# Two residual group-norm convolutions: statistics summed ahead of the add, and the row ends' pair computed with the ordinary weights and corrected

## The diff under test

The sums of `reduce_partials` are issued in the same round of the loop but ahead of its add, where they stood behind its two transposes. In layer 0, the first pair is computed with all others, with the ordinary weights over 512 columns; three products of 64 columns per row group, on a slot of `evens` that holds both end pixels of the rows, subtract what the ordinary weights took in wrongly. VectorE fills that slot with two copies and one small transpose for each image.

```diff
-TURNS = HALVES * ROUNDS + 1
+TURNS = HALVES * ROUNDS + 4
...
+def turned_by(p, f):
+
+    return TURNS * p + (TURNS if f == ROUNDS - 1 else HALVES * (f + 1) + 1)
...
-            def wrap_pair(t, side, i):
-                at, part = NTAP + 2 + t, slice(0, Q)
+            def wrap_pair(t):
                 for r in range(QUADS):
                     rows = slice(Q * r, Q * (r + 1))
-                    done = nc.tensor.matmul(ps_y[part, r, 0:HQ], w0[rows, at * Q:(at + 1) * Q],
-                                            N0[rows, side, i:i + HQ],
-                                            start=False, stop=False, skip_group_check=True)
-                if t == 1:
-                    for r in range(QUADS):
-                        rows = slice(Q * r, Q * (r + 1))
-                        done = nc.tensor.matmul(ps_y[part, r, 0:HQ], w0[rows, (NTAP + 1) * Q:(NTAP + 2) * Q],
-                                                center[0][rows, :].to_broadcast([Q, HQ]),
-                                                start=False, stop=False, skip_group_check=True)
-                return done
+                    at = NTAP + 2 + t if t < TAPS else NTAP + 1
+                    source = N0[rows, PAIRS + 1, t:t + HQ] if t < TAPS else center[0][rows, :].to_broadcast([Q, HQ])
+                    nc.tensor.matmul(ps_y[0:Q, r, 0:HQ], w0[rows, at * Q:(at + 1) * Q], source,
+                                     start=False, stop=False, skip_group_check=True)
...
-                            if f or q:
-                                done = nc.tensor.matmul(ps_y[part, r, :], w0[rows, t * Q:(t + 1) * Q],
-                                                        N0[rows, k:k + EACH, i:i + HQ],
-                                                        start=(t == 0), stop=(t == NTAP - 1))
-                            else:
-                                nc.tensor.matmul(ps_y[part, r, HQ:WIDE], w0[rows, t * Q:(t + 1) * Q],
-                                                 N0[rows, k + 1:k + EACH, i:i + HQ],
-                                                 start=(t == 0), stop=False, skip_group_check=True)
-                    if f == 0:
-                        done = wrap_pair(t, side, i)
+                            done = nc.tensor.matmul(ps_y[part, r, :], w0[rows, t * Q:(t + 1) * Q],
+                                                    N0[rows, k:k + EACH, i:i + HQ], start=(t == 0),
+                                                    stop=(t == NTAP - 1), skip_group_check=True)
+                    if f == 0 and t < TAPS + 1:
+                        wrap_pair(t)
...
             def turn_in(p, f):
...
                 for a in range(HALVES):
                     dve.wait_ge(image_in[a], 16 * (ROUNDS * p + f + 1))
+                if f == 0:
+                    if p:
+                        dve.wait_ge(turned_in, TURNS * p)
+                    nc.vector.tensor_copy(ends[:, :, 0, :], raw[:, :, 0:C]).then_inc(turned_in, 1)
+                for a in range(HALVES):
...
                 if f == ROUNDS - 1:
                     nc.vector.transpose(turned[:, :, 0, :], raw[:, :, ROW - Q:ROW]).then_inc(turned_in, 1)
+                    nc.vector.tensor_copy(ends[:, :, 1, :], raw[:, :, ROW - C:ROW]).then_inc(turned_in, 1)
+                    dve.wait_ge(turned_in, TURNS * (p + 1) - 1)
+                    nc.vector.transpose(turned[:, :, PAIRS + 1, :],
+                                        ends[:].rearrange("p a w c -> p a (w c)")).then_inc(turned_in, 1)
...
+                    if p < IMAGES and f == ODDS_SUM - 1:
+                        reduce_partials(1, p)
                     if p < IMAGES and f == ODDS_SUM:
                         variance(1, p)
+                    if p + 1 < IMAGES and f == EVENS_SUM - 1:
+                        reduce_partials(0, p + 1)
                     if p + 1 < IMAGES and f == EVENS_SUM:
                         variance(0, p + 1)
                     if p:
                         add(1, p - 1, f)
...
                     if p:
                         turn_out(p - 1, f)
-                    if p < IMAGES and f == ODDS_SUM - 1:
-                        reduce_partials(1, p)
-                    if p + 1 < IMAGES and f == EVENS_SUM - 1:
-                        reduce_partials(0, p + 1)
```

More of the change, by code:

```diff
@@ L102, in build @@
         raw = sb("raw", [P, HALVES, ROW])
-        N0 = sb("evens", [P, PAIRS + 1, HQP])
+        N0 = sb("evens", [P, PAIRS + 2, HQP])
         T1 = [sb(f"odds{i}", [P, SLOTS + 1, HP]) for i in range(2)]
@@ L111, in build @@
         cst = sb("constants", [P, CST])
-        w_plain = [sb("weights0", [P, (2 * NTAP + 2) * Q]), sb("weights1", [P, (NTAP + 1) * Q])]
-        w0 = sb("scaled0", [P, (2 * NTAP + 2) * Q])
+        w_plain = [sb("weights0", [P, (NTAP + TAPS + 2) * Q]), sb("weights1", [P, (NTAP + 1) * Q])]
+        w0 = sb("scaled0", [P, (NTAP + TAPS + 2) * Q])
         w1 = [sb(f"scaled1{i}", [P, (NTAP + 1) * Q]) for i in range(2)]
         mixed = sb("mixed", [P, SIDES, Q])
-        zeros = sb("zeros", [P, PAIRS + 1])
+        cut = sb("cut", [P, TAPS * Q])
+        ends = sb("ends", [P, HALVES, 2, C])
+        zeros = sb("zeros", [P, PAIRS + 2])
         acc = [sb(f"partial{y}", [P, ROUNDS]) for y in range(2)]
@@ L130, in build @@
         perm = cst[:, 0:SIDES * Q].rearrange("p (s m) -> p s m", s=SIDES)
-        keep_side = cst[:, SIDES * Q:2 * SIDES * Q].rearrange("p (s m) -> p s m", s=SIDES)
+        drop_side = cst[:, SIDES * Q:2 * SIDES * Q].rearrange("p (s m) -> p s m", s=SIDES)
         same_group = cst[:, 2 * SIDES * Q:(2 * SIDES + 1) * Q]
@@ L174, in load @@
                 if p:
-                    sp.wait_ge(turned_in, TURNS * (p - 1) + (TURNS if f == ROUNDS - 1 else HALVES * (f + 1)))
+                    sp.wait_ge(turned_in, turned_by(p - 1, f))
                 if ROUNDS * p + f:
@@ L265, in folds @@
                 for d in range(1, 2 * ROUNDS):
-                    pool.wait_ge(turned_in, TURNS * p + HALVES * (freed_with(FOLD * d + FOLD - 1) + 1))
+                    pool.wait_ge(turned_in, turned_by(p, freed_with(FOLD * d + FOLD - 1)))
                     if d == 1:
@@ L438, in stats_of_evens @@
             def stats_of_evens(p, f):
-                act.wait_ge(turned_in, TURNS * p + HALVES * (f + 1))
+                act.wait_ge(turned_in, turned_by(p, f))
                 pairs = freed(f)
@@ L536, in weights @@
                     ends = w_plain[y][:, (NTAP + 2) * Q:].rearrange("p (t m) -> p t m", m=Q)
[L537 to L540, removed]
+                    far = cut[:].rearrange("p (t m) -> p t m", m=Q)
+                    make(nc.vector.tensor_tensor(
+                        ends, taps[:, 0:TAPS, :], drop_side[:, 0, :].unsqueeze(1).to_broadcast([P, TAPS, Q]), ALU.mult))
+                    make(nc.vector.tensor_tensor(
+                        far, taps[:, TAPS:NTAP, :], drop_side[:, 1, :].unsqueeze(1).to_broadcast([P, TAPS, Q]),
+                        ALU.mult))
+                    make(nc.vector.tensor_tensor(ends, ends, far, ALU.add))
                     make(nc.vector.tensor_reduce(pad, ends.rearrange("p t m -> p m t"), AX.X, ALU.add))
-                    make(nc.vector.tensor_tensor(pad, whole, pad, ALU.subtract))
+                    make(nc.vector.tensor_scalar(ends, ends, -1.0, None, ALU.mult))
             def turn_in(p, f):
@@ L672, in constants @@
     perm = np.stack([(c_in == c_out) & (a_in == 1 - s) & (a_out == s) for s in range(SIDES)], 1)
-    keep_side = np.stack([np.broadcast_to(a_out == s, (P, Q)) for s in range(SIDES)], 1)
+    drop_side = np.stack([np.broadcast_to(a_out == 1 - s, (P, Q)) for s in range(SIDES)], 1)
     per = C // GN_GROUPS
@@ L677, in constants @@
     drop = ((quad == 0) & (a == 0)) | ((quad == QUADS - 1) & (a == 1))
-    return np.concatenate([perm.reshape(P, -1), keep_side.reshape(P, -1), group, ~drop[:, None], drop[:, None]],
+    return np.concatenate([perm.reshape(P, -1), drop_side.reshape(P, -1), group, ~drop[:, None], drop[:, None]],
                           axis=1).astype(np.float32)
```

## The computation

```python
def _gn(v, G=8, eps=1e-5):            # mean and variance of each image's channel pairs
    g = v.reshape(B_, H_, W_, G, C_ // G)
    m = jnp.mean(g, axis=(1, 2, 4), keepdims=True)
    s = jnp.var(g, axis=(1, 2, 4), keepdims=True)
    return ((g - m) / jnp.sqrt(s + eps)).reshape(v.shape)

def _L0_conv_ref(inputs, u, v, w, b):
    kern = jnp.einsum('lj,lk,li->ijkl', u, w, v)
    out = lax.conv_general_dilated(inputs, kern, window_strides=(1, 1), padding='SAME', ...)
    return jax.nn.relu(out + b)

x = x + _L0_conv_ref(_gn(x), L0_conv_u, L0_conv_v, L0_conv_w, L0_conv_b)
x = x + _L1_conv_ref(_gn(x), L1_conv_u, L1_conv_v, L1_conv_w, L1_conv_b)
```

## Where the time went without the edit

| | |
|---|---|
| median of three runs | 5166.48 us |
| profiled execution | 5165.69 us |
| its span | 5163.9 us |
| TensorE (PE) busy | 4731.3 us, 92% |
| VectorE (DVE) busy | 2715.9 us, 53% |
| ScalarE (ACT) busy | 2198.9 us, 43% |
| GpSimd (POOL) busy | 1261.3 us, 24% |
| mean granted TensorE clock | 0.967 |

### One profiled run, no edit

How to read it: one execution, slowest core, us unless ns; L and a number is a source line. 1 busy time by engine, 2 the same in 40 slices (tenths; PEclk the granted TensorE clock), 3 DMA queues, 4 the chain that set the end, 5 groups by cost and what they waited for, 6 DMA issues and landing times.

```text
span 5163.9 us, 291702 instructions
## 1 busy us (share of the span) xinstructions
PE 4731.3 (92%) x139776; PEld 2677.6 (52%) x139776; DVE 2715.9 (53%) x3148; ACT 2198.9 (43%) x2242; POOL 1261.3 (24%) x1093
## 2 busy tenths in 40 slices
PE   6999999999999999999999999999999999999999
PEld 3555555555554555555555555555554555555555
DVE  4555555555555555555555555555555555555554
ACT  4343443444434434444344443443434434434343
POOL 3231222322212223122232231222312222222120
PEclk9999999999999999999999999999999999999999
DMA  3333333333333333333333333333333333333322
GB/s 113 102 108 109 105 113 106 112 109 106 113 106 105 113 106 109 109 110 109 106 112 109 110 108 109 102 116 104 110 105 110 111 104 112 109 102 117 103 84 97
DMA packets 542288, 555.89 MB, mean 108 GB/s; under 512 B 16432, under 2 KB 541104, under 8 KB 541104
## 3 DMA queue, kind: packets, MB, share of 16 engines
q1 hardware_dynamic: 541104, 537.22, 31.8%
HBM read 268.72 MB, written 268.44 MB: 104 GB/s over the span
## 4 chain that ended last, share of the span: by engine, by line
PE 88%; issue 9%; ACT 0%; DVE 0%; ACTq 0%; DVEq 0%
PE ps_y L379 35%; PE ps_y L337 26%; PE ps_x L404 11%; PE ps_x L359 9%; PE ps_y L341 4%; PE ps_y L311 2%; PE ps_x L292 1%; PE ps_x L302 0%; ACT relu L459 0%; PE ps_y L317 0%; ACT relu L462 0%; DVE result L564 0%; DVE pixels L579 0%; ACTq L457 0%; DVEq L95 0%
## 5 line engine op out<-in xcount | busy, mean ns | idle before, releaser
L379 PE MATMUL ps_y<-odds,scaled 32*32 32x512 f32 x49152 | 1876.0, 645 | 3.8 <-issue 0.5
L337 PE MATMUL ps_y<-evens,scaled 32*32 32x512 f32 x46080 | 1741.9, 598 | 11.6 <-issue 2.4
L379 PEld LDWEIGHTS ps_y<-odds,scaled 32*32 32x32 f32 x49152 | 879.0, 106 | 820.2 <-issue 414.8
L564 DVE TENSOR_TENSOR result<-ps_x,relu 128x2048 f32<-128x2048 f32 x256 | 586.7, 2292 | 1170.1 <-PE ps_x L404 920.7
L567 DVE TENSOR_TENSOR odds<-ps_x,relu 128x2048 f32<-128x2048 f32 x256 | 586.8, 2292 | 1125.7 <-PE ps_x L359 874.2
L462 ACT ACTIVATE relu<-ps_y,bias 128x2048 f32<-128x2048 f32 x256 | 503.7, 1968 | 1567.4 <-PE ps_y L379 1416.0
L337 PEld LDWEIGHTS ps_y<-evens,scaled 32*32 32x32 f32 x46080 | 816.7, 103 | 608.0 <-issue 185.5
L273 POOL TENSOR_TENSOR fold<-fold,evens 128x1024 f32<-128x1024 f32 x384 | 844.2, 2198 | 567.3 <-DVE evens L551 490.3
L459 ACT ACTIVATE relu<-ps_y,bias 128x2048 f32<-128x2048 f32 x256 | 503.6, 1967 | 932.4 <-PE ps_y L311 493.7
L404 PE MATMUL ps_x<-odds,constants 32*32 32x512 f32 x16384 | 776.7, 606 | 0.0
L359 PE MATMUL ps_x<-evens,constants 32*32 32x512 f32 x16384 | 767.9, 596 | 0.0
(11 more groups left out here) (46 smaller groups left out, 1513.3 us busy)
## 6 DMA issues: line engine op xcount, KB each, us to landing
out<-pixels SPq DMA_DIRECT2D x512, 512.0 KB, 3.5
raw<-in_x SPq DMA_DIRECT2D x256, 512.0 KB, 3.9
raw<-in_x SPq DMA_DIRECT2D x128, 576.0 KB, 4.2
raw<-in_x SPq DMA_DIRECT2D x128, 448.0 KB, 3.5
parameters<-in_params SPq DMA_DIRECT2D x2, 96.5 KB, 2.0
constants<-in_consts SPq DMA_DIRECT2D x1, 81.0 KB, 2.1
```

The costliest lines, as they stand in the source:

```text
L337: done = nc.tensor.matmul(ps_y[part, r, :], w0[rows, t * Q:(t + 1) * Q], N0[rows, k:k + EACH, i:i + HQ], start=(t == 0), stop=(t == NTAP - 1))
L379: done = nc.tensor.matmul(ps_y[Q * r:Q * (r + 1), q, :], w1[p % 2][Q * q:Q * (q + 1), t * Q:(t + 1) * Q], t1[Q * q:Q * (q + 1), k:k + EACH ...
L564: nc.vector.tensor_tensor(T2[:].rearrange("p q k h -> p q (k h)"), ps_x[:], R[:], ALU.add).then_inc(added, 1)
```

## A guess before measuring

The prediction took TensorE, busy 92% of the span, to bound the kernel, with almost all its idle time before the statistics products. Its sum, 5166 - 353 - 160 - 20 = 4633 us, gave a forecast of 4630 us, between 4575 and 4700.

## On the chip

The edit saved 9.4% of the run time.

The changed kernel takes 4680.15 us (median of four runs, 4676.86 to 4681.31); the kernel before took 5164.54 us over the runs beside it. The ratio is 0.9062, with a 95% interval of 0.9046 to 0.9077: 484 us less. The prediction was 4630 us in a range of 4575 to 4700 us. It had the direction and the mechanism right and was 50 us too low.

A forecast was written before the change was run, and what follows sets the result against it.

The forecast's parts named there:

- The moved sums fit into idle time: VectorE: fold ends at 2458.3 us, its sum starts at 2472.79; VectorE is free near 2461, before the add can start.
- The risk that it named, a late fold that delays the add: VectorE in order: moved sum waits for late fold or square, add late, clock falls; 5190 us; slower by over 0.3%: 0.02.
- The waits, 353 us: TensorE's two waits before the statistics products (line 292) both go: 5.6 us in each of 63 images, 353 us.
- The slow clock behind the waits, 160 us: Statistics rounds: TensorE no longer partly at 1.2 GHz after idle time; 3.5 us of the pair's 9.1, 160 us taken overall.
- the 10 us that it took off: Slow-clock term: the whole run's mean clock of 0.967 allows only some 170 us, of which 160 us was taken.
- 18.2 us for two plain rounds: The two statistics rounds: two plain rounds and 0.35 us for the products would take 18.2 us instead of 27.3.
- The row ends' pair, 20 us: First round, 9.75 us against 8.73: 28 small products become 16, wide ones get 64 columns more; 0.3 us an image, 20 us.
- an undisturbed length for every round that has no wait: TensorE's rounds: an undisturbed round costs 8.73 us, three take 26.20; used as the length of the statistics rounds without waits.
- the prediction's first two terms: Statistics rounds: 353 us for TensorE's waits that go, and 160 us for the slow clock behind them.

## Review

### Why the prediction was right, and where its sum was 50 us off

**The main cause.** VectorE had summed the statistics' partial results up behind the add and two transposes of a round, and TensorE stood still in the middle of the next round's taps until they came, 2.04 and 3.58 us in each image. Moving these sums ahead of the add, and nothing else, gives a ratio of 0.9141 (0.9129 to 0.9154): 444 of the 484 us. The idle time of TensorE before the statistics products fell from 391.7 to 43.7 us with that alone.

**The moved sums fit into idle time: right.** The prediction said that the inputs were ready and VectorE free at about the time at which the sum would now run. The trace after has the fold's end at 2451.04 us, its sum at 2453.31, and the next add 2.00 us behind it, released by the relu. The risk that it named, a late fold that delays the add, did not come.

**The waits, 353 us: right.** 391.7 - 45.0 = 347 us went.

**The slow clock behind the waits, 160 us: right, as far as the runs can tell.** With late sums but the waits filled by products that are thrown away, the kernel took 0.9752 of the time before, 128 us less, and the mean granted clock rose from 0.967 to 0.998. As the filling itself adds work, 128 us is a lower bound. An estimate from the clock record of the kernel before is higher: TensorE was busy for 303 us at the lower level between the start-up and the end, and at twice the clock half of that, 152 us, would be saved. The prediction took the term from the mean clock, which also counts low clock in places that cost next to nothing: 17.1 us of it before the second image's first round (TensorE was idle for most of it) and 9.5 us at the end; the 10 us that it took off come close to them. (Its 18.2 us for two plain rounds holds with 0.35 us of statistics products in each of them; the medians came out at 17.98 us together.)

**The row ends' pair, 20 us: too low, and for another reason than products saved.** The first output pair of each row now takes 16 small products instead of 28. Alone this gave 0.9940 (0.9928 to 0.9953), 31 us; beside the moved sums 41 us (0.9141 against 0.9062). The mean of its round in the traces before and after showed 0.23 us an image, 14 us, because the round had become longer for another reason in between. With the sums alone moved, the round with the pair, untouched, went from 9.80 to 10.09 us; with the pair changed as well it came to 9.57, so in equal surroundings the pair is worth 0.52 us an image. With loads and stores cut to an eighth, only 7 us of the 41 were left.

**The term that was missing: stretched rounds, about 30 us in the statistics rounds and 50 to 63 us in all** (0.8 us an image by the means over the medians, 1.0 us by the means with whole transfers against those of an eighth of the data). The prediction gave TensorE an undisturbed length for every round that has no wait. In the changed kernel the means of the statistics rounds are 9.25 and 9.23 us with medians of 9.00 and 8.98. When loads and stores moved an eighth of the data, these means fell to 9.04 and 8.99, the pair's round from 9.57 to 9.18, and the kernel to 0.8919 (0.8906 to 0.8932) of the time before, 74 us below the changed kernel. Such a stretched round of the changed kernel, by the windows and by TensorE's timeline:

```profile
core 0: us, PE busy (x) PEld busy (x) DVE busy (x) ACT busy (x) POOL busy (x), PEclk, DMA share, GB/s
2384.38:2394.52 10.14, 9.96 (x291) 5.16 (x288) 6.06 (x12) 2.05 (x4) 0.00 (x0) 1.00 0.34 107
...
2456.41:2465.41 9.00, 9.00 (x294) 4.99 (x288) 6.07 (x12) 2.06 (x4) 0.00 (x0) 1.00 0.39 122
```

```profile
2387.87 2.23 PE L374 MATMUL ps_y<-odds,scaled 32*32 32x512 f32 x51
2390.28 1.76 PE L374 MATMUL ps_y<-odds,scaled 32*32 32x512 f32 x38 [0.18 <-issue]
```

Both are the same round of two consecutive images, at a granted clock of 1.00 and with the same number of weight loads (288). The first is 1.14 us longer, and TensorE waits in it for nothing that the profile shows ("issue"): products without a wait between them start late.

The instruction stream carries about half of these late starts. The instruction queue brings 1083 packets of 16.4 KB, in the median one every 4.2 us, and they are TensorE's: its 277,247 instructions in the trace (276,480 products and weight loads, the rest mostly waits) are 1083 times 256 but for one, and where 17,952 more of them were added to the kernel before to fill its waits, 70 packets more came. In the trace the starts of consecutive TensorE instructions lie 0.69 to 1.5 us apart 48 times in the changed kernel behind its start-up, 63 times with the sums alone, and 5 and 10 times when these two move an eighth of the data; before the 48, the last two instruction packets had started 5.0 us apart in the median. Counted through in the order of their starts, 24 of the 48 fall on one and the same place of 256, where an even spread would put none or one: the border between two packets. The late start at 2390.28 us above is one of them; its packet had started 5.42 us behind the one before and landed 1.60 us earlier.

The next table counts, over some 1050 borders in each trace, those at which a start comes over 0.3 us behind the one before it, and adds these distances up. "Sums alone" and "pair alone" are kernels with one half of the change. At the other places of 256 such starts number 5 or 6 in the median.

```
                                          late starts    us
kernel before                                  49       32.4
pair alone                                     30       18.2
sums alone                                    101       68.8
both: the changed kernel                       52       32.5
sums alone, an eighth of the data              12        6.2
both, an eighth of the data                     6        2.4
```

In the changed kernel 46 of the 52 packets had landed less than 1.7 us before the late start, where the median of all is 2.1. These 46 took no longer to land than others (0.93 us against 1.00 in the median), but they started late: 44 of them in the midst of a burst of image data (packets with less than 0.1 us between them), in the median 0.18 us before its end. Of the other packets 42% started in a burst. By these times image data hold up instruction packets, and those hold up TensorE. What in the hardware makes a packet wait for the end of a burst was not tested, and the other half of the 48 is open: 23 of those 24 lie within 20 instructions behind a quarter of a packet. The Trainium skill (Runtime: NRT & Kernel Launch, Instruction fetch mechanics) says that an engine's instructions are refilled in blocks of 16 KiB over a DMA queue and calls the cost of a block's border "mostly hidden"; the packets here have that size, and at some 1000 of the 1050 borders it is hidden indeed.

The table also tells what the pair is worth: with the sums moved, changing it takes away 36 us of late starts at the borders, of 41 us in all, and 14 us of 31 with the waits in place. And it tells what moving the sums costs: 36 us more of late starts, which the pair's change takes away again. The places are others: 30 of the 49 in the kernel before lay in the pair's round and 11 in conv1's rounds 1 to 3; in the changed kernel it is 22 and 28. While TensorE stood in its waits, its instructions could catch up; that would explain the rise, but it is argued from these numbers and not shown.

By the mean rounds of the two traces, over 62 images, the statistics rounds gave 7.72 us each image, 479 us, where the prediction's first two terms had 513; the pair's round gave 14 us where it had 20; and the round behind the statistics lost 4. That makes 489 us, the difference of the two profiled executions (5165.69 and 4676.86 us); the medians of the runs differ by 484. The 0.25 us by which the mean of each statistics round lies above its median are 31 of the 34 us that are missing in the first of them.

### What to carry to other kernels

Look for the small serial step that a busy engine waits for, and ask whether its inputs are ready before the long instructions that stand ahead of it in its engine's order: here a few small sums, the longest of 1.2 us, issued behind the add and the transposes of their round, cost 8.6% of the kernel's time. A wait of TensorE costs more than its length when the clock falls behind it (128 us or more beside 347 here), and filling the wait with products that are thrown away shows that part by itself. Where waits are taken away from an engine with a dense instruction stream, expect its rounds to come out longer than the undisturbed ones of the trace before: here the statistics rounds had means of 9.25 and 9.23 us over medians of 9.00 and 8.98, and the plain rounds before (8.74 to 8.76 us, at their medians) gave no sign of it. Where an engine starts late and waits for nothing that the profile shows, count whether the late starts fall on the borders of its instruction packets.

### What the runs showed of the hardware that was not expected

The granted clock fell behind waits of 2 us alone: with only the first wait of an image left (63 waits, 125 us), 43 of 62 rounds had slow products behind it (12.5 us and more instead of 11.2), and the clock was at its lower level for 150 us, 44 times, between the start-up and the last image.

Instruction packets of TensorE that start in the midst of a burst of image data can come late enough to be waited for: 101 late starts at packet borders, 68.8 us, in the kernel with the sums alone moved, and 12, 6.2 us, when it moves an eighth of the data.

An addition of one element in a partition took 2.16 us on VectorE. With the sums moved, it meets the first fold on GpSimd; in the timelines of the changed kernel:

```profile
2444.15 6.89 POOL L280 TENSOR_TENSOR fold<-fold,evens 128x1024 f32<-128x1024 f32 x3 [4.86 <-DVE evens L561]
...
2444.21 2.16 DVE L606 TENSOR_TENSOR sums<-sums 128x1 f32<-128x1 f32 x1
2446.40 0.16 DVE L607 TENSOR_REDUCE sums<-partial 128x1 f32<-128x4 f32 x1
2447.61 2.29 DVE L571 TENSOR_TENSOR result<-ps_x,relu 128x2048 f32<-128x2048 f32 x1 [1.05 <-PE ps_x L399]
```

The fold had begun 0.06 us earlier and lasts 2.2 us (the mean of 384), and the addition ends when it does; in the kernel before, where it ran at another time, its median was 0.21 us. The reductions around it, with one input, take 0.16 us. It cost nothing here, since 1.05 us are left before the add. The Trainium skill (SBUF — State Buffer, SBUF: two separate sides) describes such a pair of ports, held by VectorE operations with two inputs in the memory or by GpSimd for a whole instruction, with the loser blocked; the 2.16 us agree with it.
